# A decoder layer on one core: attention products on GpSimd, Wo rounded in quarters, a router that ranks in two groups, constant matmuls in TensorE's waits

## What was changed

- **Attention.** VectorE's product L1005 goes; GpSimd makes both products of a row, each waiting for its own reciprocal. The last transposes (row 7, second half) go to banks 0 and 1 and don't wait for ScalarE's copy of the first half. The weighted values wait for each half's copy by itself.
- **Wo.** ScalarE rounds it in four pieces of 512 columns in rows 3 to 6. Its low half moves from GpSimd to VectorE, behind row 6's att_lo. The projection's first tile runs its eight products with att_hi before it waits for att_lo.
- **x2_lo.** The seven differences move from GpSimd to VectorE: four among the projection's tiles, one between the two rankings, one behind them, one behind the slots. The selection waits for them tile by tile.
- **Router.** The logits themselves are ranked, not their exponentials: a difference, one comparison against a constant that is 0 or, for a lower number, -1e-37, and a sum. Tiles 0 to 4 are ranked first, then tiles 5 and 6, whose logits go to bank 6. The exponential, `pick1`, `pick2` and the row maximum come after the experts' order. ScalarE normalises tile 6 before it rounds tile 5.
- **Constant matmuls.** `keep_warm(bank, n)` issues n matmuls of 128 columns on `ones`, as the start does: 8 before and 8 after the first row's transposes, 4 before and 4 after the last row's weighted values, 5 behind tile 4's routing, 9 behind the last, 3 behind the ranks.

The core of the diff:

```diff
-            pool.memset(lower[:], 1.0).then_inc(consts, 1)
+            pool.memset(lower[:], 0.0).then_inc(consts, 1)
...
-                pool.wait_ge(s_total, n + 1)
-                pool.tensor_tensor(s, s, bc(row_sum[:, n % 2, 8:16].unsqueeze(2), [L, 8, L]), ALU.mult)\
-                    .then_inc(s_norm[1], 1)
+                for r in range(2):
+                    pool.wait_ge(s_total, 2 * n + r + 1)
+                    s = heads8(probs, n, r)
+                    pool.tensor_tensor(s, s, bc(row_sum[:, n % 2, 8 * r:8 * r + 8].unsqueeze(2), [L, 8, L]), ALU.mult)\
+                        .then_inc(s_norm[r], 1)
-            pool.wait_ge(w_lo, WO)
-            for i in (WO, FIRST, FIRST + 1):
+            pool.wait_ge(w_lo, WO + 1)
+            for i in (FIRST, FIRST + 1):
...
-                if n == N // 2:
-                    split_hi(WO)
+                if WO_FROM <= n < WO_FROM + 4:
+                    cols = slice((n - WO_FROM) * 512, (n - WO_FROM + 1) * 512)
...
+                    part = act.activation(whi[WO % RING][:, cols], raw[WO % RING][:, cols], ACT.Copy)
...
+                if n == N - 2:
+                    split_lo(WO)
+            def x2_low(t):
+                r = rows(t)
+                dve.wait_ge(x2_hi_done, t + 1)
+                dve.tensor_tensor(x2_lo[0:r, t, :], x[0:r, t, :], f(x2_hi[0:r, t, :]), ALU.subtract)\
+                   .then_inc(x2_lo_done, 1)
...
+            def ranked(t0, t1):
...
+                link(dve.tensor_tensor(g4, other, mine, ALU.subtract))
+                link(dve.tensor_tensor(gt[:, ts, :], gt[:, ts, :],
+                                       bc(lower[:].rearrange("p e o -> p (e o)").unsqueeze(1), [P, n, E * E]),
+                                       ALU.is_gt))
+                link(dve.tensor_reduce(rank[:, ts, :], g4, AX, ALU.add))
...
+            ranked(0, FIRST_RANKED)
+            x2_low(TILES - 3)
+            ranked(FIRST_RANKED, TILES)
+            x2_low(TILES - 2)
             dve.wait_ge(rank_mm, 1)
...
+            x2_low(TILES - 1)
...
+            def keep_warm(b, n):
+
+                for _ in range(n):
+                    pe.matmul(bank[:, b, 0:P], ones[:], ones[:], start=True, stop=True)
...
+            pe.wait_ge(at_hi, N)
...
                 for k in range(KD):
-                    mm = mm3(bank[0:r, t % 4, :], [a[:, k, t * P:t * P + r] for a in (att_hi, att_lo)],
-                             [a[:, k, :] for a in wh(WO)], k == 0, k == KD - 1)
+                    pe.matmul(o, att_rows(att_hi, k, t), w_h[:, k, :], start=(k == 0), stop=False)
+                    pe.matmul(o, att_rows(att_hi, k, t), w_l[:, k, :], start=False, stop=False)
+                if t == 0:
+                    pe.wait_ge(at_lo, N)
+                for k in range(KD):
+                    mm = pe.matmul(o, att_rows(att_lo, k, t), w_h[:, k, :], start=False, stop=(k == KD - 1))
...
+                if t == TILES - 2:
+                    pe.wait_ge(r2_done, 4)
+                    keep_warm(3, WARM_LAST)
             route(TILES - 1)
-            pe.wait_ge(sel_done, 1)
+            pe.wait_ge(r2_done, TILES)
+            keep_warm(3, WARM_RANK)
+            pe.wait_ge(sel_done, 2)
...
-                pe.wait_ge(x2_lo_done, TILES)
...
+                                pe.wait_ge(x2_lo_done, t + 1)
```

More of the change, by code:

```diff
@@ L53 @@
 EPS = 1e-5
+TIE = 1e-37
+FIRST_RANKED = TILES - 2
+WO_FROM = 3
 WARM = 5
+WARM_LAST = 5
+WARM_RANK = 9
+WARM_SLOT = 3
+WARM_FILL = 8
+WARM_DRAIN = 4
 MASKED = -1e30
@@ L280, in decoder_layer, with turn_bank, logit_bank @@
     X_PARTS = [(slice(0, 2), slice(0, HT)), (slice(2, KD), slice(0, HT)), (slice(0, KD), slice(HT, T))]
+    def turn_bank(n, r):
+        return 0 if (n, r) == (N - 1, 1) else 4
+    def logit_bank(t):
+        return 6 if t >= FIRST_RANKED else 7
     def v_bank(g, t):
@@ L496, in _ @@
                     .then_inc(w_lo, 1)
[L498 to L502, removed]
             pool.wait_ge(rows_ready, 1)
@@ L1000, in normalised @@
                 link(dve.tensor_reduce(total, heads8(probs, n, r), AX, ALU.add))
[L1001 to L1004, removed]
-                    dve.tensor_tensor(heads8(probs, n, r), heads8(probs, n, r), bc(total.unsqueeze(2), [L, 8, L]),
-                                      ALU.mult).then_inc(s_norm[0], 1)
+                dve.reciprocal(total, total).then_inc(s_total, 1)
             def attended_lo(n):
@@ L1062, in _ @@
-            dve.wait_ge(lg_exped, 1)
-            mine = bc(lg_exp[:].unsqueeze(3), [P, TILES, E, E])
-            other = bc(lg_exp[:].unsqueeze(2), [P, TILES, E, E])
-            gt4, eq4 = (a[:].rearrange("p t (e o) -> p t e o", e=E) for a in (gt, eq))
-            link(dve.tensor_tensor(eq4, other, mine, ALU.is_equal))
-            dve.tensor_tensor(gt4, other, mine, ALU.is_gt)
-            link(dve.tensor_tensor(eq[:], eq[:], bc(lower[:].rearrange("p e o -> p (e o)").unsqueeze(1),
-                                                    [P, TILES, E * E]), ALU.mult))
@@ L1321, in project @@
                     mm.then_inc(o_mm, 1)
+            def keep_warm(b, n):
+                for _ in range(n):
+                    pe.matmul(bank[:, b, 0:P], ones[:], ones[:], start=True, stop=True)
             pe.wait_ge(consts, 10)
-            for _ in range(WARM):
-                pe.matmul(bank[:, 3, 0:P], ones[:], ones[:], start=True, stop=True)
+            keep_warm(3, WARM)
             w_hi0, w_lo0 = wh(V0)
@@ L1462, in probs_turned @@
                 pe.wait_ge(s_norm[r], n + 1)
-                if 2 * n + r:
+                b = turn_bank(n, r)
+                if b == 0:
+                    pe.wait_ge(s_read, 2 * N)
+                elif 2 * n + r:
                     pe.wait_ge(pt_done, 2 * n + r)
@@ L1515, in route, with att_rows @@
                 for k in range(KD):
-                    mm = pe.matmul(bank[0:r, 7, t * E:(t + 1) * E], x2_feat[:, k, t * P:t * P + r], wr[:, k, :],
+                    mm = pe.matmul(bank[0:r, logit_bank(t), t * E:(t + 1) * E], x2_feat[:, k, t * P:t * P + r], wr[:, k, :],
                                    start=(k == 0), stop=(k == KD - 1))
                 mm.then_inc(lg_mm, 1)
-            pe.wait_ge(at_lo, N)
+            def att_rows(a, k, t):
+                return a[:, k, t * P:t * P + rows(t)]
             pe.wait_ge(w_lo, WO + 1)
-            pe.wait_ge(s_read, 2 * N)
-            pe.wait_ge(pt_done, 2 * N)
+            pe.wait_ge(at_hi, N)
             for t in range(TILES):
```

71 lines of the change are left out of this document (48 added, 23 removed).

## The computation

```python
# 1: gated block; the sequence mix is a Toeplitz product over the 8 rows of axis 0
u, v = silu(rms(x) @ u_w.T + u_b), silu(rms(x) @ v_w.T + v_b)
x = layernorm(x + (u * toeplitz(v)) @ o_w.T + o_b + x)
# 2: attention, 16 heads of 32, 8 batch rows of 100 queries; keys and values from ctx, causal, so 100 of 722
q, k, v = x @ Wq.T + bq, ctx @ Wk.T + bk, ctx @ Wv.T + bv
p = softmax(where(causal, -inf, q @ k.T / sqrt(32)))
x = layernorm(x + (p @ v) @ Wo.T + bo)
# 3: mixture of 8 experts (512 -> 2048 -> 512), the two best of each token, weights normalised over the two
gate = top2(softmax(x @ Wr.T))
x = layernorm(x + sum_e gate[e] * (silu(x @ W1[e].T) @ W2[e].T))
```

## Where the time went without the edit

| | |
|---|---|
| median of 3 runs | 691.3 us (689.32 to 694.09) |
| the profiled execution | 689.83 us, span 688.2 us |
| TensorE busy | 620.1 us (90%) |
| VectorE, ScalarE, GpSimd busy | 444.9, 337.7, 125.3 us |
| mean granted TensorE clock | 0.942 of 2.4 GHz |
| attention, router, experts | about 178 to 258, 258 to 311, 311 to 657 us |

### One profiled run, no edit

One profiled execution on the slowest core, in us unless ns is written; L12 is line 12 of the kernel. 1 busy time (PEld: TensorE's weight loads), 2 busy tenths in 40 slices (PEclk: granted clock), 3 DMA queues, 4 the chain that ended last, 5 costly groups with the idle time before them and its releaser, 6 DMA issues.

```text
span 688.2 us, 9207 instructions
## 1 busy us (share of the span) xinstructions
PE 620.1 (90%) x3642; PEld 524.2 (76%) x3642; DVE 444.9 (65%) x563; ACT 337.7 (49%) x414; POOL 125.3 (18%) x127
## 2 busy tenths in 40 slices
PE   7999999999889779789999999999999999997810
PEld 5799877799777668678888888888888888776700
DVE  3656545463589956476776757667677686665846
ACT  4834432054345545506655555565565564645613
POOL 2150000005255556327000000000000000000053
PEclk9999999999989999758999999999999999998955
DMA  8990042018000004007674756666575565664345
GB/s 318 400 376 1 1 185 90 1 62 291 0 2 1 2 20 165 1 31 272 232 262 156 270 172 224 219 206 224 172 259 190 206 231 193 250 249 152 123 115 186
DMA packets 25556, 112.03 MB, mean 163 GB/s; under 512 B 3714, under 2 KB 4738, under 8 KB 15530
## 3 DMA queue, kind: packets, MB, share of 16 engines
q1 hardware_dynamic: 20528, 98.30, 39.9%
q0 software_dynamic: 3088, 9.73, 4.2%
q10 hardware_dynamic: 1898, 3.41, 1.3%
HBM read 93.94 MB, written 17.50 MB: 162 GB/s over the span
## 4 chain that ended last, share of the span: by engine, by line
PE 74%; DVE 11%; ACT 5%; issue 4%; DMA 3%; POOL 2%; ACTq 1%; SPq 0%; POOLq 0%; DVEq 0%
PE bank L1270 15%; PE bank L1272 15%; PE bank L1271 14%; PE bank L1571 14%; PE bank L1563 7%; PE bank L1604 2%; PE bank L1305 2%; DVE probs L988 2%; DMA x<-in_x_tok 2%; PE bank L1483 2%; DVE row_sum L1000 1%; POOL picked L532 1%; PE bank L1618 1%; DVE row_max L994 1%; ACT whi L761 1%
## 5 line engine op out<-in xcount | busy, mean ns | idle before, releaser
L1571 PE MATMUL bank<-xg_cat,whi 128*128 128x480 f32 (+3 forms) x512 | 157.7, 372 | 5.5 <-DVE hidden L1172 5.5
L1144 DVE TENSOR_TENSOR wlo<-raw,whi 128x2048 fp32r<-128x2048 f32 x54 | 123.1, 2292 | 42.2 <-ACT whi L753 42.2
L753 ACT ACTIVATE whi<-raw 128x2048 fp32r<-128x2048 f32 x54 | 102.3, 1909 | 29.9 <-PE bank L1272 23.7
L1563 PE MATMUL bank<-xg_cat,wlo 128*128 128x240 f32 (+3 forms) x512 | 115.3, 266 | 0.0
L1571 PEld LDWEIGHTS bank<-xg_cat,whi 128*128 128x128 f32 x512 | 91.8, 194 | 13.3 <-DVE hidden L1172 5.2
L1563 PEld LDWEIGHTS bank<-xg_cat,wlo 128*128 128x128 f32 x512 | 97.5, 195 | 5.4
L1270 PE MATMUL bank<-whi,h_hi 128*128 128x512 f32 (+3 forms) x240 | 96.3, 401 | 3.1 <-DVE h_lo L1183 3.1
L1272 PE MATMUL bank<-whi,h_lo 128*128 128x512 f32 (+3 forms) x240 | 95.3, 397 | 0.0
L1271 PE MATMUL bank<-wlo,h_hi 128*128 128x512 f32 (+3 forms) x240 | 95.2, 397 | 0.0
L738 ACT ACTIVATE hidden<-hidden 128x480 f32<-128x480 f32 (+3 forms) x64 | 35.3, 552 | 85.1 <-DVE hidden L1172 85.1
L1172 DVE TENSOR_TENSOR hidden<-bank,cross 128x480 f32<-128x480 f32 (+3 forms) x64 | 37.6, 587 | 33.4 <-ACT cross L732 33.4
(11 more groups left out here) (234 smaller groups left out, 1175.9 us busy)
## 6 DMA issues: line engine op xcount, KB each, us to landing
raw<-in_ffn_pieces SPq DMA_DIRECT2D x67, 1024.0 KB, 4.9
raw<-in_pieces SPq DMA_DIRECT2D x11, 1024.0 KB, 10.7
routed<-zeros SPq DMA_DIRECT2D x24, 256.0 KB, 7.4
expert_out<-zeros SPq DMA_DIRECT2D x11, 256.0 KB, 6.3
xg<-routed POOLq DMA_DIRECT2D x8, 256.0 KB, 3.9
expert_out<-y_sb ACTq DMA_DIRECT2D x8, 256.0 KB
x<-in_x_tok SPq DMA_DIRECT2D x1, 1536.0 KB, 11.3
out<-x SPq DMA_DIRECT2D x6, 256.0 KB, 2.6
```

Source lines behind the costliest of these rows:

```text
L753: act.activation(whi[i % RING][:], raw[i % RING][:], ACT.Copy).then_inc(w_hi, 1)
L1144: dve.tensor_tensor(wlo[i % RING][:], raw[i % RING][:], f(whi[i % RING][:]), ALU.subtract)\
L1563: pe.matmul(o[:, 0:c], w_l[:, k, ft * P:(ft + 1) * P], xg_cat[:, k, 0, 0:c], start=False, stop=False)
L1571: mm = pe.matmul(o.rearrange("p (x c) -> p x c", x=2), w_h[:, k, ft * P:(ft + 1) * P], xg_cat[:, k, :, 0:c], start=(k == 0), stop=(k == KD ...
```

## Expected

The prediction took VectorE's 8.54 us row to bound the attention and a dependent chain, partly at 1.2 GHz, the router; 691.3 - 10.1 (attention) - 3.2 (router) = 678 us, range 669 to 687.

## Timing with the edit

Run time went down by 2.6%.

The changed kernel takes 674.62 us (median, 673.45 to 674.91), the kernel before 692.69 in the same comparison; the ratio is 0.974, 95% interval 0.969 to 0.979. Forecast were 678 us and faster. Profile against profile it is 674.74 against 689.83 us, so 15.1 us of the 18.1 between the medians can be looked for in the traces.

The account below looks back on a forecast made before the run.

Parts of the forecast that it names:

- VectorE's cycle, product by product: Attention: dropping VectorE's 0.91 us product cuts its row from 8.54 to 7.63 us, gaining 7.3 us by the last row.
- Rival 3: Attention: GpSimd becomes the bound, at 2.5 us an instruction 701 us in all; 8% with what resembles it.
- The slack of 0.4 us: Attention, GpSimd: a second-half product ends 1.6 us into VectorE's next cycle, the subtraction behind it is wanted at 2.0.
- Wo in quarters: Attention's end: four roundings of about 0.5 us fit ScalarE's waits in rows 3 to 6, regaining 1.8 us.
- Tail: Last reciprocal to output projection: 6.6 us instead of 8.5, 1.9 less, of which 0.9 is the wait for att_lo.
- Net: Attention's total: 11.0 us gained, less 0.9 us that TensorE waits at its first transposes, leaves 10.1, bounds 7 and 11.
- The third outcome: Router: the clock falls, the nine fillers bring it back by their end, W1's second quarter comes 3.2 us earlier; taken as forecast.
- rival 1: Router: the clock is held at 2.4 GHz throughout, 7.5 us gained there, 673.7 us in all; chance 22%.
- place0 plus 12.05 us: Router: VectorE's bookkeeping behind place0 grows from 10.7 to 12.05 us before W1, late next if the selection gets faster.
- all three outcomes: Router clock: stays at 2.4 GHz, 7.5 us gained; falls and stays down, 2.0 lost; falls and fillers restore it, 3.2 gained.
- Forecast 13.3 us: Whole kernel: the gain of 10.1 us from the attention and 3.2 us from the router.
- the offset from profile to median: Whole kernel: median of three, 691.3 us, lies 1.5 above the profiled 689.8; the prediction added this to its sum.

Follow-up runs that it names:

- run 7: Changed kernel with Wo rounded in one piece on ScalarE after row 4, as before, its difference still on VectorE: 674.89 us, ratio 0.974 to the kernel before.
- run 1: Changed kernel without the router's 17 constant matmul calls, those of the attention kept: 673.76 us, ratio 0.972 to the kernel before.
- Run 3: Kernel before with only nine constant matmul calls added ahead of the ranks: 689.53 us against 693.45, ratio 0.996.
- run 6: Changed kernel with the first half's product back on VectorE, GpSimd keeping the second half's: 682.43 us, ratio 0.984 to the kernel before.
- run 8: Changed kernel with VectorE's two differences for block 0's rows moved ahead of the gates: 674.84 us, ratio 0.973 to the kernel before.
- run 5: Changed kernel without the attention's 24 constant matmul calls, those of the router kept: 674.15 us, ratio 0.972 to the kernel before.

## Afterwards

### Where the prediction held and where not

- **VectorE's cycle, product by product.** Right: 7.58 us for a forecast 7.63, products of 1.52 us, 7.04 us when undone for a forecast 7.3. Rival 3 (GpSimd the bound) needed 2.13 us an instruction. The slack of 0.4 us on GpSimd is there as waits of 0.36 and 0.40 before its subtractions.
- **Wo in quarters, 1.8 us.** The wait was read rightly as lost, its cure not: the moved products take it away without the quarters, which add 0.4 us at the last reciprocal (run 7). The step that failed is crediting the quarters with a loss that the products cure too. That the 3.52 us row was the clock wasn't seen. The sum of the two terms came out even so, by luck in its parts: the last reciprocal came 69.78 - 60.15 = 9.6 us sooner for 9.1 forecast, 9.2 of it with the products alone where 7.3 was forecast for them.
- **Tail, 1.9 us.** 8.49 - 6.91 = 1.6. Held: L968 waits for GpSimd, so 0.6 us of the projection's 11.2 didn't reach the transposes (0.9 forecast). The Trainium skill (SBUF — State Buffer, Who interferes with whom) says that a VectorE instruction with two SBUF inputs contends with a GpSimd instruction that reads SBUF, and that their shared port pair is an exclusive lock; the 3.36 us of L968 against its 0.16 agree. Net 10.6 us for 10.1.
- **The clock in the router.** The third outcome happened, and run 1 shows its cause; that the clock is back by the fillers' end holds in four of the seven traces with nine. The measured total lies closer to rival 1's 673.7 than to 678, but rival 1 is out: the clock was 0.50 from 276 to 284 us. The Trainium skill (TensorE: Matmul & The Clock Gate, Part 1) has the throttled level as the default, which activity lifts; the fillers agree, and the selection, 14.00 of 14 us busy at 0.50 in run 1, still does not.
- **place0 plus 12.05 us.** Right: 297.16 - 285.29 = 11.87, and VectorE ends W1's first wait, as the prediction said it would with the clock up.
- **What the fillers are worth.** This was not asked: all three outcomes carried the fillers' cost, and none was worked out without fillers. That one gains as much (run 1), so the forecast gain came, but the clock's return was not needed for it. The router's 4.0 us come from the new ranking; the clock's 2.2 us on the selection and 1.1 on W1 pay for the 3.5 us that the fillers delay it.
- **The size.** Forecast 13.3 us, between profiles 15.1: attention 0.5 more, router 0.8 more, 0.7 behind W2's start (runs there differ by as much, 362.5 to 363.7), less 0.25 by which the changed kernel's attention began later. The other 1.5 is the offset from profile to median: it was carried over to the changed kernel, whose profiled run lies at its median. Why most runs of the kernel before are slower than its profiled one isn't shown; one trace hints at the clock. Run 3's is of the same program up to the router, and its clock was 0.50 from 257 to 264 us, through the end of the attention, where the profile of before has 1.00.

What stays open: what made the clock fall. Waits of TensorE stood ahead of most falls (2.77 us at 239.59 before, 1.66 in run 6, 2.37 in run 8, 3.44 in the changed kernel), none above 1.07 us was in run 5's attention; but no fall followed the 1.90 us at 257.87 before, and the fall near 274.5 us came under transposes and 8-column products with hardly a wait; no run took one of these alone. Nor is it settled how many fillers bring it back in every run, and when.

### To carry to other kernels

Before crediting filler matmuls with a faster stage, work out the kernel without them too: a filler ahead of a wait is free only while the wait is longer than it, and here the same change shortened that wait. When three chains (the product at a low clock, the bookkeeping behind it, the rows for the next block) end within a few microseconds of each other, removing one gave nothing here, so list what each later stage waits for before moving anything. And where two edits may cure the same stall, count it once; only a run that undoes one of them tells which of them cures it.

### What the chip showed unexpectedly

- A wait of 2.37 us on TensorE in the middle of full-speed matmuls was followed by about 3 us at the lower clock (run 8), so it may have cost more than its length; 3.44 us in the changed kernel was followed by the same (0.57 from 298 to 302 us).
- By its mean clock the same program gets the clock back in some runs and not in others: with four fillers 672.0 to 673.2 us at a mean clock of 0.958 to 0.961, or 676.4 to 677.2 at 0.950.
- GpSimd's product with a broadcast operand on 100 x 800 takes 1.52 us, VectorE's 0.99: 1.5 times, and not slower beside VectorE's mask additions and maxima.
